# Attention values loaded into the columns of their head instead of whole rows masked by ScalarE

### What does this kernel compute?

```python
qkv = (xn @ qkv_w.T + qkv_b).reshape(Bx, Nx, 3, H, hd).transpose(2, 0, 3, 1, 4)   # 32 x 36 tokens, H=12, hd=16
q, k, v = (qkv[0], qkv[1], qkv[2])
attn = jax.nn.softmax(jnp.einsum('bhqd,bhkd->bhqk', q, k) * scale, axis=-1)
o = jnp.einsum('bhqk,bhkd->bqhd', attn, v).reshape(Bx, Nx, C)
x = x + (o @ proj_w.T + proj_b)
...
```

### Which lines change?

The tile `VS` is cleared once by GpSimd near the start. Each half group is then loaded by 12 transfers, one for each of three heads of a set and each of four images, and each writes only the 17 columns of that head in the four sets. ScalarE's masks and their semaphores go, and the products wait for the 12 transfers.

```diff
-spread:0:1 spread:1:1 pv:1 vt:2 ... s:9 s:10 pt:3 vl:0:1 s:11 vm:0:1
+spread:0:1 spread:1:1 pv:1 vt:2 ... s:9 s:10 pt:3 vl:0:1 s:11
...
-        v_masked = [sem(f"v_masked{i}") for i in range(2 * G)]
+        values_cleared = sem("values_cleared")
...
                     src = v_dram[GT * g:GT * (g + 1), :].rearrange("(i t) c -> t i c", t=NT)[:, images, :]
+                    if g == 0 and half == 0:
+                        sp.wait_ge(values_cleared, 1)
                     for h in range(HS):
-                        sp.dma_start(VS[NT * h:NT * (h + 1), images, :], src).then_inc(v_loaded[2 * g + half], 16)
+                        for i in range(4 * half, 4 * half + 4):
+                            sp.dma_start(VS[NT * h:NT * (h + 1), i, :].rearrange("p (s x) -> p s x", s=NS)[:, :, HW * h:HW * (h + 1)],
+                                         src[:, i - 4 * half, :].rearrange("p (s x) -> p s x", s=NS)[:, :, HW * h:HW * (h + 1)]).then_inc(v_loaded[2 * g + half], 16)
...
             pool.memset(VT[:, :, :, HD:HW], 1.0).then_inc(ones_set, 1)
+            pool.memset(VS, 0.0).then_inc(values_cleared, 1)
...
-                if kind == "vm":
-
-                    half = step[1]
-                    act.wait_ge(v_loaded[2 * g + half], 16 * HS)
-                    for h in range(HS):
-                        v = VS[:, 4 * half:4 * half + 4, :].rearrange("p i (s x) -> p i s x", s=NS)[:, :, :, HW * h:HW * (h + 1)]
-                        A(v, v, ACT.Copy, scale=const_("slab", HS * NT)[:, HD * h:HD * h + 1]).then_inc(v_masked[2 * g + half], 1)
...
-                    pe.wait_ge(v_masked[2 * gg + q // 2], HS)
+                    pe.wait_ge(v_loaded[2 * gg + q // 2], 16 * HS * 4)
```

More of the change, by code:

```diff
@@ L141 @@
 vm:0:0 vm:1:0 exp:3 s:4 exp:4 s:5 exp:5 rv:6 turn:b:2 rv:7 rv:8 pt:0 pt:1 ff:3 stats:b:3 apply:b:3 qk:1 pv:0
-spread:0:1 spread:1:1 pv:1 vt:2 pt:2 turn:b:3 sc:0:1 s:6 exp:6 s:7 sc:1:1 exp:7 s:8 s:9 s:10 pt:3 vl:0:1 s:11 vm:0:1
+spread:0:1 spread:1:1 pv:1 vt:2 pt:2 turn:b:3 sc:0:1 s:6 exp:6 s:7 sc:1:1 exp:7 s:8 s:9 s:10 pt:3 vl:0:1 s:11
 qk:2 spread:0:2 spread:1:2 vt:3 exp:8 exp:9 exp:10 exp:11 ot:0 pv:2 ot:1 pv:3 sc:0:2 vl:1:1 s:12 s:13 pt:4 pt:5 s:14
[L144 to L147, removed]
+s:15 exp:12 exp:13 qk:3 spread:0:3 spread:1:3 ot:2 pv:4 sc:1:2 s:16 s:17 pt:6 ot:3 pv:5 vl:0:2 sc:0:3 pt:7 s:18
+s:19 s:20 s:21 ot:4 ot:5 pv:6 pv:7 proj:0 base:0 exp:14 exp:15 exp:16 exp:17 pt:8 stats:g:0 pt:9 ot:6 ot:7
+vl:1:2 pv:8 pv:9 proj:1 vl:0:3 apply:g:0 exp:18 exp:19 pt:10 pt:11 exp:20 ot:8 ot:9 pv:10 pv:11 turn:g:0 exp:21
+sc:1:3 s:22 s:23 logits:0 ot:10 proj:2 vl:1:3 exp:22 exp:23 pt:12 pt:13 stats:g:1 ot:11 pv:12 apply:g:1
 base:1 pv:13 pt:14 pt:15 ot:12 turn:g:1 pv:14 ot:13 pv:15 ot:14 stats:g:2 logits:1 apply:g:2 ot:15 proj:3 stats:g:3
```

### What does the profiler show before the change?

One profiled execution on the slowest core, in us unless ns is written; L12 is line 12 of the kernel. 1 busy time (PEld: TensorE's weight loads), 2 busy tenths in 40 slices (PEclk: granted clock), 3 DMA queues, 4 the chain that ended last, 5 costly groups with the idle time before them and its releaser, 6 DMA issues.

```text
span 338.8 us, 7332 instructions
## 1 busy us (share of the span) xinstructions
PE 304.0 (90%) x2495; PEld 257.4 (76%) x2495; DVE 198.4 (59%) x529; ACT 187.2 (55%) x491; POOL 82.6 (24%) x88
## 2 busy tenths in 40 slices
PE   8997996689698999999988999999999999999940
PEld 5985784467467696859766788798999999999930
DVE  0734998797997663145666888876244444444240
ACT  1044444924669647668778997224655555555420
POOL 9710002000000102010100001113345666666332
PEclk9999999959979999999999999999999999999995
DMA  7990000000000069169713343223123333333222
GB/s 218 359 319 10 0 3 0 1 0 2 0 0 0 0 216 333 38 175 291 231 45 82 86 116 126 80 61 103 46 41 56 57 56 57 51 53 52 28 28 23
DMA packets 24112, 29.18 MB, mean 86 GB/s; under 512 B 6138, under 2 KB 19818, under 8 KB 24074
## 3 DMA queue, kind: packets, MB, share of 16 engines
q1 hardware_dynamic: 20186, 23.87, 23.5%
q0 software_dynamic: 3888, 4.81, 9.1%
HBM read 23.56 MB, written 5.11 MB: 85 GB/s over the span
## 4 chain that ended last, share of the span: by engine, by line
PE 52%; DVE 14%; DMA 10%; ACT 9%; issue 7%; SPq 3%; POOL 2%; POOLq 1%; DVEq 0%; ACTq 0%
PE banks L1666 7%; DMA out<-ffn 6%; PE banks L1637 6%; PE banks L1505 5%; PE banks L1389 5%; PE banks L1395 4%; PE banks L1390 4%; PE banks L1646 3%; PE banks L1398 2%; ACT patch L901 2%; PE banks L1472 2%; DMA patch<-in_xp 2%; PE banks L1473 2%; PE banks L1549 1%; PE banks L1561 1%
## 5 line engine op out<-in xcount | busy, mean ns | idle before, releaser
L689 POOL TENSOR_TENSOR rs<-va,consts 128x4 f32<-128x4 f32 (+3 forms) x16 | 14.6, 914 | 187.3 <-DVE va L1040 99.3
L972 ACT ACTIVATE ffn<-banks,ffn 128x128 f32<-128x128 f32 x120 | 33.1, 376 | 29.8 <-PE banks L1646 24.4
L721 POOL DMA_INDIRECT out<-ffn x20 | 32.4, 1622 | 37.0 <-DMA out<-ffn 27.5
L1666 PE MATMUL banks<-arena,ffn 128*128 x240 | 41.1, 327 | 0.0
L1666 PEld LDWEIGHTS banks<-arena,ffn 128*128 128x128 f32 x240 | 38.7, 190 | 0.3 <-issue 0.2
L711 POOL DMA_INDIRECT vs<-xh_scratch,ffn x21 | 21.2, 1010 | 18.6 <-issue 8.2
L791 ACT ACTIVATE ht<-banks,chans 128x256 f32<-128x256 f32 (+3 forms) x32 | 16.9, 584 | 10.1 <-PE banks L1445 9.8
L1505 PE MATMUL banks<-rvw,ffn 128*128 128x192 f32 x108 | 19.2, 328 | 1.1 <-ACT ffn L872 1.1
L1338 DVE TENSOR_SCALAR kvrw<-patch,ffn 128x192 f32 x20 | 6.6, 329 | 22.8 <-issue 13.3
L1430 PEld LDWEIGHTS banks<-arena,patch 128*128 128x128 f32 x108 | 17.8, 190 | 1.9 <-issue 1.0
L1430 PE MATMUL banks<-arena,patch 128*128 128x192 f32 x108 | 19.0, 329 | 0.2
(11 more groups left out here) (233 smaller groups left out, 701.3 us busy)
## 6 DMA issues: line engine op xcount, KB each, us to landing
arena<-in_w SPq DMA_DIRECT2D x8, 576.0 KB, 7.6
patch<-in_xp SPq DMA_DIRECT2D x8, 384.0 KB, 6.2
arena<-in_w1a SPq DMA_DIRECT2D x8, 384.0 KB, 7.0
vs<-v_scratch SPq DMA_DIRECT2D x24, 114.8 KB
arena<-in_w1b SPq DMA_DIRECT2D x16, 96.0 KB, 5.8
out<-h SPq DMA_DIRECT2D x1, 864.0 KB
ffn<-in_kfw SPq DMA_DIRECT2D x1, 768.0 KB, 7.8
patch<-in_b SPq DMA_DIRECT2D x1, 768.0 KB, 4.5
```

What stands on the lines that cost most here:

```text
L721: pool.indirect_dma_start(out[:, :], bass.IndirectOffsetOnAxis(ap=IS[:, j:j + 1], axis=0), YG[j % 2], None, compute_op=ALU.add).then_inc(s ...
L972: ins = A(HST[j % 2][:, 128 * m:128 * (m + 1)], ps[:, 128 * (m % 3):128 * (m % 3 + 1)], ACT.Gelu, bias=BIAS[j % 4][:, m:m + 1])
L1666: ins = mm(ps[:, 0:C], HST[j % 2][:, 128 * k:128 * (k + 1)], W2[:, bass.ds(e, 1), C * k:C * (k + 1)], start=(k == 0), stop=(k == HB - 1))
```

### How fast was the old version?

| | |
|---|---|
| times, three runs | 338.63, 340.55, 340.59 us |
| span of the profiled execution | 338.8 us |
| TensorE busy | 304.0 us (90%) |
| VectorE busy | 198.4 us (59%) |
| ScalarE busy | 187.2 us (55%) |
| GpSimd busy | 82.6 us (24%) |
| loads of values, `vs<-v_scratch` | 24 transfers of 114.8 KB |
| masks by ScalarE, L916 | 24 |
| mean granted TensorE clock | 0.973 |

### What did the forecast say?

The prediction took SyncE's queue to become the pace: values landing at 208.8 us for a product needing them at 206.94 move the end about 2 us, dearer small pieces add 1, giving 343.5 us, between 338 and 356.

### Did it help?

The edit cost 10.8% of the run time.

The changed kernel takes 376.38 us (median of 4 runs, 376.11 to 378.56) against 339.75 us for the kernel before: a ratio of 1.108, 95% interval 1.103 to 1.114. That is 36.6 us slower. The profiled execution spans 374.3 us, 35.5 more than before.

A forecast was written before the change was run, and what follows sets the result against it.

The forecast's parts named there:

- The price of a transfer: Issue on SyncE's queue: each new transfer kept at 0.43 us for its 144 pieces, 12 x 0.43 = 5.2 us a half group.
- The movement in the DMA engines: Loads of values: 1,728 pieces per half group at 47 ns each, 5.1 us, so the issue and movement limits agree.
- The queue becomes the pace of the last four half groups: From about 184 us: four times 5.2, two stores (0.9), landing (3.1) give 208.8 us for values needed at 206.94.
- The first three half groups have slack: Loads of values before the last four half groups: their new transfers on SyncE's queue were taken to have slack.
- ScalarE's gain: Attention, about 145 to 210 us: without masks ScalarE about 2.6 us ahead before the 185.9 us product, about 4 at the end.
- the predicted 3 us: End of the kernel: about 2 us later with the queue as pace, and 1 us more for dearer small pieces.

### Why was the prediction wrong?

**The main cause.** The change made the kernel 36.6 us slower (339.75 to 376.38 us) because SyncE, which issues its transfers one after the other, took 0.80 us for each of the 96 new transfers and became the pace from 144 to 237 us. It took 0.757 us, not 0.39, to issue one because the source of each transfer, 36 tokens times 4 sets of columns in rows of 204 values, lies at one even step of 51 values, was carried by the program as 144 pieces in one dimension, and no longer had the shape of its destination, 36 x 4. With the rows of the scratch lengthened to 208 values, and the transfers left as they are, the issue took 0.387 us and the kernel 349.18 us; with the same pieces grouped by set instead of by image it took 347.44 us. So 27 to 29 of the 36.6 us are the merged source.

**The price of a transfer: wrong, and the step that failed.** The prediction kept 0.43 us for each new transfer since it has as many pieces as an old one, 144, and got 5.2 us for a half group. It measured 9.6 to 10.4 us. The size of the pieces, which the prediction feared, was not the reason: 144 pieces of 68 bytes were issued in 0.387 us when the source kept two dimensions. The number of pieces was no measure either: 36 pieces took 0.366 us. With the same pieces regrouped by set the next transfer did start 0.43 us after the last, and that kernel's 347.44 us lie 4 us from the 343.5 forecast: the rest of the sum held far better than this term.

**The movement in the DMA engines: wrong, without harm.** The prediction took 47 ns for each piece, as for pieces of 816 bytes, and found both limits equal. In the changed kernel the engines were 15% busy between 190 and 200 us, while the queue issued 10 / 0.80 = 12.5 transfers of 144 pieces: 0.15 x 16 x 10 / 1,800, or an estimated 13 ns each. Movement was not the limit there, and the kernel regrouped by set shows the same: with as many packets and bytes on SyncE's queue, 31,418 and 22.00 MB, it was 29 us faster. When GpSimd issued a third of the transfers, the kernel fell from 376.4 to 358.1 us.

The Trainium skill, DMA: Bandwidth & Descriptors, section Issuing engines are not separate DMA queues, says that issuing from several engines only saves the sequencer's time to start a transfer, "which is usually small relative to the DMA itself". The first half agrees with that run; the second doesn't fit this case, with 0.757 us of issue for each transfer and engines that were 15% busy.

**The queue becomes the pace of the last four half groups: right in kind.** The prediction let them follow one another on the queue, from 184 us on, when a product frees their buffer, and had their values landed at 208.8 us. They did follow without a pause, but from 196.98 to 237.03 us, and the product that needs the last of them ran at 238.65. The start was 13.0 us late; with two stores among them the four took 40.1 us instead of 21.7, 18.4 more, of which four times 9.6 instead of 5.2 us are 17.6; the landing came 1.6 us after the issue instead of 3.1. Together these are the 29.9 us between 208.8 and 238.65.

**The first three half groups have slack: wrong at the price that was measured.** The values of the first group did arrive in time. But their 24 transfers held the queue for 20.24 us instead of 3.99, and the expert weights and the store of the third batch of values stand behind them. That store was issued at 175.59 instead of 167.63 us. Behind it came the third half group, and from 186.44 to 196.87 us the fourth, which the prediction names nowhere; so the last four started at 196.98 us. The queue, and with it the chain of waits, had no pause from 144 us on. ScalarE also waited 8.5 us for the third store to land, but beside the queue: that wait added nothing to the chain. With the cheap issue (the same pieces regrouped by set) the slack was there: the third store left at 167.18 us, and the last four half groups started at 187.9 us, when the product before them had freed the buffer.

**Half the clock: not foreseen.** TensorE waited 7.52 us for the last values, and between 240 and 247 us its granted clock was 0.50, or 1.2 GHz. Between the last product and the store of the expert tables the loss grew from 32.0 to 34.8 us.

**ScalarE's gain: oversized.** The prediction gave the removed masks 4 us and took the stretch from 173 to 201 us as nearly all ScalarE's. ScalarE is busy there most of the time, but the chain of waits before has about 11 us of ScalarE in it and 14 of TensorE, which holds it almost alone from 189 to 199 us. With the masks left out and the old transfers kept, the stretch from the store of the second batch to the store of the expert tables was 1.4 us shorter (86.99 against 88.35 us, one execution each). With the new transfers and the masks kept the kernel took 386.8 us, 10 us more than without them. A mask in ScalarE's fixed order waits for its transfer and holds up all that stands behind it, so what its removal is worth depends on how late the transfer is.

**What stays open.** With the cheap issue the kernel is still slower than before: 347.44 against 339.36 us with the pieces regrouped by set (a ratio of 1.020, 1.011 to 1.029), more than the predicted 3 us. The trace of that run shows where, though no run tested it: the products with the values were 1.0 us late at 190 us; two of them then waited 1.36 and 1.68 us for values, while the chain lay on the queue from 187.9 to 199.3 us; and the stretch from the second of them to the next product took 9.33 us instead of 6.78, with TensorE's granted clock at 0.50 from 203 to 208 us. From there to the store of the expert tables the loss stayed at 6.6 us. Why a merged source takes twice as long to issue isn't shown, only that it does; nor whether it is the merging itself or that the two sides differ, since no run had both sides merged.

### What carries over to other kernels?

Price a transfer by the time of its issue, from a row with the same shape on both sides, and count all issues of the queue it stands in, with what else waits behind them. Look at how the program carries the two sides: when one side has merged into an even row and the other has not, try another grouping or a longer row; either brought the issue from 0.757 to 0.387 us here. Four times as many transfers can cost more than the work of an engine that they save, even if that engine is busy and they move a third of the bytes.

### What did the runs show of the hardware that was not expected?

- Issue time went neither by pieces nor by bytes: 0.366 us for 36 pieces of 68 or of 816 bytes, 0.376 for 72, 0.387 for 144 pieces of 68 and 0.388 of 204 bytes, and 0.757 us for 144 pieces of 68 or 136 bytes whose source was merged into one dimension.
- Pieces of 68 bytes were cheap to move: an estimated 13 ns of an engine each, by the DMA share, where the same estimate gives 47 for those of 816 bytes.
- GpSimd issued four of the dear transfers in 2.43 us, 0.61 each, less than SyncE's 0.80. Its queue had 1,024 packets more for the 32 transfers, SyncE's 4,992 fewer.

The Trainium skill, Perfetto Trace Analysis, section DMA Instruction — HWDGE (DVE, Sync), says that the shown time of a transfer's instruction runs until its descriptors are made and the sequencer is free, not until the data has moved. The trace agrees: the new instruction is longer than the old, 0.757 against 0.387 us, for a twelfth of the bytes, and the last one ended at 237.0 us where its data landed at 238.5.
